# The first head group's maxima turned in two halves, with a reordered opening and the second bias as rounded rows

## The edit

The first group's maxima are negated, turned and written in two halves of two heads each: 7 maximum units are made ahead of slot 0 instead of 13, and slots 1 to 8 make two each instead of slots -1 and 1. The second half is written after the first six score units. In the opening the order on ScalarE, GpSimd and the DMA queue changes, one key tile is placed by VectorE, and the zeroing of the fourth group's keys goes from ahead of the slots to slot 1. The gate of batch 0 is placed one or two slots later from `rows_T` on, with a sixth hidden unit ahead of the end of attention. The product of the shares with the second bias, an FP32 matmul of 8 rows, becomes a rounded one over 128 rows that hold a high and a low part of both factors.

```diff
-AHEAD_FIRST = 13
-CATCH_UP = (-1, 1)
+AHEAD_FIRST = 7
+CATCH_UP = tuple(range(1, 9))
 SLOT_FIRST = -AHEAD_FIRST
 SLOT_ATTEND = UNITS * HEAD_SLOTS
 SB = 8
-BEFORE_END = (89, 92, 94, 95, 95)
+BEFORE_END = (88, 90, 91, 94, 95, 95)
 ROWS_BEFORE = 2
 STACKED_GROUPS = 2
-PLACED_ON_SCALAR = (0, 1)
+PLACED_BY_DMA = 3
 W_PIECES = 4
 LATE = 4
 ZERO_STEPS = (2, 1, GH, GH)
-WARM_UPS = 8
+WARM_UPS = 10
...
-        put(first + UNITS * GH - 1 - (AHEAD if gg else AHEAD_FIRST), "neg_max", gg)
-        put(first - (ROWS_BEFORE if gg else 1), "max_rows", gg)
-        put(first - (ROWS_BEFORE if gg else 1), "put_rows", gg)
+        if gg:
+            put(first + UNITS * GH - 1 - AHEAD, "neg_max", gg)
+            put(first - ROWS_BEFORE, "max_rows", gg)
+            put(first - ROWS_BEFORE, "put_rows", gg)
+        else:
+            for half in range(2):
+                done = next(slot for slot in range(SLOT_FIRST, SLOT_ATTEND) if UNITS * GH // 2 * (half + 1) - 1 in max_units(slot))
+                put(done, "neg_max", 0, half)
+                rows = UNITS * GH // 2 * half - 1
+                put(rows, "max_rows", 0, half)
+                put(rows, "put_rows", 0, half)
...
-            (82, ("first_scaled", 0)), (77, ("first_scaled", 1)), (83, ("rows_T",)),
-            (83, ("copy_rows",)), (82, ("split_rows",)), (86, ("logits",)), (85, ("copy_logits",)),
-            (87, ("logits_T",)), (87, ("less_max",)), (87, ("exp_logits",)), (87, ("find_top",)),
-            (89, ("place_shares",)), (91, ("weights_T",)), (91, ("copy_weights",)), (89, ("spread",))))
+            (82, ("first_scaled", 0)), (77, ("first_scaled", 1)), (84, ("rows_T",)),
+            (84, ("copy_rows",)), (82, ("split_rows",)), (86, ("logits",)), (87, ("copy_logits",)),
+            (89, ("logits_T",)), (87, ("less_max",)), (90, ("exp_logits",)), (87, ("find_top",)),
+            (89, ("place_shares",)), (93, ("weights_T",)), (93, ("copy_weights",)), (89, ("spread",)),
+            (94, ("share_high",)), (94, ("share_low",))))
...
-    put(s + 4, "biases_out", 0)
+    put(s + 10, "biases_out", 0)
...
+            (s + 30, ("share_high",)), (s + 32, ("share_low",))))
...
-    put(s + 40, "biases_out", 1)
+    put(s + 50, "biases_out", 1)
...
+            place_keys(0, PLACED_BY_DMA)
+            place_keys(1, 0)
+            write_stack(0, 1, (0, 1))
+            place_keys(1, 1)
+            write_stack(0, 1, (2,))
+            write_stack(0, 0)
+            place_keys(1, 2)
+            place_keys(1, 3)
...
-            G.memset(queries[DATA:P, STACKED_GROUPS:NG, :].bitcast(F32), 0.0).then_inc(queries_zeroed, 1)
-            pool.wait_ge(queries_zeroed, 1)
-            G.memset(lgT[:, :], 0.0).then_inc(lgT_set, 1)
-            pool.wait_ge(lgT_set, 1)
-            G.memset(queries[DATA:P, NG:B * NG, :].bitcast(F32), 0.0).then_inc(queries_zeroed, 1)
-            pool.wait_ge(queries_zeroed, 2)
...
+            pool.wait_ge(own_low_done, 2)
+            G.memset(queries[DATA:P, STACKED_GROUPS:NG, :].bitcast(F32), 0.0).then_inc(queries_zeroed, 1)
+            pool.wait_ge(queries_zeroed, 1)
+            G.memset(share_rows[:, :].bitcast(F32), 0.0)
+            G.memset(b2_rows[:, :].bitcast(F32), 0.0).then_inc(rows_zeroed, 1)
+            G.memset(lgT[:, :], 0.0).then_inc(lgT_set, 1)
+            pool.wait_ge(lgT_set, 1)
+            G.memset(queries[DATA:P, NG:B * NG, :].bitcast(F32), 0.0).then_inc(queries_zeroed, 1)
+            pool.wait_ge(queries_zeroed, 2)
...
+                data = slice(0, DATA if n < UNITS * GH else P)
                 for i, at in MAX_UNITS[u]:
                     mm = nc.tensor.matmul(max_bank(n)[1][:, at:at + P * (i + 1)],
-                                          queries[:, NG * b + g, P * i:P * i + P],
-                                          k_head[:, h, 0:P * (i + 1)], start=True, stop=True, skip_group_check=True)
+                                          queries[data, NG * b + g, P * i:P * i + P],
+                                          k_head[data, h, 0:P * (i + 1)], start=True, stop=True, skip_group_check=True)
...
-            def max_rows(n):
+            def max_rows(n, half=1):
                 b, g = divmod(n, NG)
-                pe.wait_ge(nm_done, NG * b + g + 1)
+                pe.wait_ge(nm_done, rows_count(n, half))
                 if n == 0:
                     pe.wait_ge(ident_r_set, 1)
-                take("M", (rows_put, NG * b + g + 1))
+                take("M", (rows_put, rows_count(n, half)))
...
-                    pe.wait_ge(rows_put, NG * b + g + 1)
+                    pe.wait_ge(rows_put, rows_count(NG * b + g, int(n > 0)))
+                if n == UNITS * GH // 2:
+                    pe.wait_ge(rows_put, rows_count(0))
...
-                pe.wait_ge(packed_loaded, 16)
-                pe.wait_ge(scT_copied, b + 1)
+                pe.wait_ge(b2_rows_set, 2)
+                pe.wait_ge(share_rows_done, b + 1)
                 for half in range(2):
                     at = slice(half * T // 2, (half + 1) * T // 2)
-                    mm = nc.tensor.matmul(y_half(b, half), packed[0:E, B2:B2 + C], scT[:, b, at], start=False, stop=False)
+                    mm = nc.tensor.matmul(y_half(b, half), b2_rows[:, :], share_rows[:, at], start=False, stop=False)
+                mm.then_inc(biases_done, 1)
...
-            def put_rows(gg):
-                act.wait_ge(mr_done, gg + 1)
+            def put_rows(gg, half=1):
+                act.wait_ge(mr_done, rows_count(gg, half))
+                if gg == 0 and half:
+                    act.wait_ge(st_done, UNITS * GH // 2)
...
+            def share_high(b):
+                act.wait_ge(scT_copied, b + 1)
+                act.wait_ge(rows_zeroed, 1)
+                if b:
+                    act.wait_ge(biases_done, b)
+                for at in (0, ROWS):
+                    A(share_rows[at:at + E, :], scT[:, b, :], ACT.Identity).then_inc(share_high_done, 1)
...
-            for n in range(2 * STACKED_GROUPS):
-                if n == 2:
-                    act.wait_ge(*stacked(0))
-                    act.wait_ge(row_of_set, 1)
-                    act.wait_ge(keys_zeroed[0], ZERO_STEPS[0])
-                    for j in PLACED_ON_SCALAR:
-                        A(k_head[:, j, :], high[:, KEYS[0], :].bitcast(F32), ACT.Identity,
-                          bias=one_rows[:, j:j + 1], scale=row_of[:, j:j + 1]).then_inc(keys_in[j], 16)
-                high_qk(n)
+            def place_keys(j):
+                act.wait_ge(*stacked(0))
+                act.wait_ge(row_of_set, 1)
+                act.wait_ge(keys_zeroed[0], 1)
+                A(k_head[:, j, :], high[:, KEYS[0], :].bitcast(F32), ACT.Identity,
+                  bias=one_rows[:, j:j + 1], scale=row_of[:, j:j + 1]).then_inc(keys_in[j], 16)
+            high_qk(0)
+            high_qk(1)
+            place_keys(0)
+            scale_queries(2)
+            scale_queries(3)
+            place_keys(2)
+            high_qk(2)
+            high_qk(3)
             for w in (1, 0):
                 split_own(0, w)
-            zero_keys(3)
             for slot in range(SLOT_FIRST, SLOT_END):
                 if 0 <= slot < SLOT_ATTEND:
                     exp_unit(slot)
+                if slot == 1:
+                    zero_keys(3)
...
-            V.tensor_copy(k_head[:, 2:GH, :], one_rows[:, 2:GH].unsqueeze(2).broadcast_to([P, 2, T])).then_inc(keys_zeroed[0], 1)
+            j = PLACED_BY_DMA
+            V.tensor_copy(k_head[:, j, :], one_rows[:, j:j + 1].broadcast_to([P, T])).then_inc(keys_zeroed[0], 1)
...
+            def bias_rows():
+                dve.wait_ge(packed_loaded, 16)
+                dve.wait_ge(rows_zeroed, 1)
+                b2 = packed[0:E, B2:B2 + C]
+                link(V.tensor_copy(b2_rows[0:E, :], b2))
+                V.tensor_tensor(b2_rows[ROWS:ROWS + E, :], b2, b2_rows[0:E, :].bitcast(F32), ALU.subtract).then_inc(b2_rows_set, 1)
+                V.tensor_copy(b2_rows[2 * ROWS:2 * ROWS + E, :], b2).then_inc(b2_rows_set, 1)
+            def share_low(b):
+                dve.wait_ge(share_high_done, 2 * b + 1)
+                V.tensor_tensor(share_rows[2 * ROWS:2 * ROWS + E, :], scT[:, b, :], share_rows[0:E, :].bitcast(F32),
+                                ALU.subtract).then_inc(share_rows_done, 1)
...
-            def neg_max(n):
+            def neg_max(n, half=None):
                 g = n % NG
-                dve.wait_ge(smax_done, UNITS * GH * (n + 1))
+                heads = slice(0, GH)
                 if n == 0:
+                    heads = slice(GH // 2 * half, GH // 2 * (half + 1))
+                    dve.wait_ge(smax_done, UNITS * GH // 2 * (half + 1))
                     dve.wait_ge(nmax_set, 1)
+                    if half:
+                        dve.wait_ge(mr_done, 1)
+                else:
+                    dve.wait_ge(smax_done, UNITS * GH * (n + 1))
                 if n >= 2:
-                    dve.wait_ge(mr_done, n - 1)
```

(39 more changed lines are left out.)

## The computation

```
scores = einsum('bqhd,bkhd->bhqk', q, k) * attn_scale[0]      # 16 heads of 8, 512 tokens, 128 channels
attn = softmax(where(mask, -inf, scores), axis=-1)            # mask in chunks of 64
x = layernorm(x + einsum('bhqk,bkhd->bqhd', attn, v).reshape(B, T, C) @ Wo.T + bo)
logits = x @ Wg                                               # 8 experts, the two largest shares, renormalised
h = relu(einsum('ebsd,edh->ebsh', x masked, W1) + b1)         # 256 hidden units each
y = sum over e of scores_e * (h_e @ W2_e + b2_e)
out = layernorm(x + y)
```

## Where the time went without the edit

| what | value |
|---|---|
| median of 3 runs | 176.44 us (175.0 to 178.12) |
| profiled execution, its time | 175.71 us |
| profiled execution, span of core 0 | 174.0 us |
| TensorE busy (matmul) | 153.0 us, 88% |
| VectorE busy | 110.7 us, 64% |
| ScalarE busy | 103.7 us, 60% |
| GpSimd busy | 57.4 us, 33% |
| exponentials of scores, ScalarE, 96 | 45.7 us |
| masked maxima, VectorE, 128 | 59.4 us |

### One profiled run, no edit

One profiled execution on the slowest core, in us unless ns is written; L12 is line 12 of the kernel. 1 busy time (PEld: TensorE's weight loads), 2 busy tenths in 40 slices (PEclk: granted clock), 3 DMA queues, 4 the chain that ended last, 5 costly groups with the idle time before them and its releaser, 6 DMA issues.

```text
span 174.0 us, 2915 instructions; the slowest of 8 cores (171.4 to 174.0 us)
## 1 busy us (share of the span) xinstructions
PE 153.0 (88%) x893; PEld 105.5 (61%) x893; DVE 110.7 (64%) x430; ACT 103.7 (60%) x203; POOL 57.4 (33%) x109
## 2 busy tenths in 40 slices
PE   6849989899989999788995879989999999999980
PEld 5548767566665656646663446537656656888850
DVE  5666988988788989485993250544844709844323
ACT  8687779667788766634766678213575445353211
POOL 7679408613448575130356113000300002200011
PEclk9987999999999999999999999999999999999998
DMA  1460585989519130000000001334400044470001
GB/s 32 152 145 11 170 251 165 309 209 240 150 25 265 46 93 0 0 0 4 0 2 0 0 4 38 100 122 152 80 0 0 2 97 146 140 167 0 0 0 60
DMA packets 8415, 14.69 MB, mean 84 GB/s; under 512 B 1456, under 2 KB 2736, under 8 KB 8144
## 3 DMA queue, kind: packets, MB, share of 16 engines
q1 hardware_dynamic: 8400, 14.51, 29.8%
HBM read 10.51 MB, written 3.70 MB: 82 GB/s over the span
## 4 chain that ended last, share of the span: by engine, by line
PE 62%; DVE 12%; ACT 7%; DMA 6%; issue 4%; POOL 1%; POOLq 0%; DVEq 0%; ACTq 0%
PE ps L888 10%; PE ps L785 9%; PE ps L756 8%; PE ps L800 7%; PE ps L914 7%; PE ps L919 6%; DMA sbc<-shares 6%; DVE ps L1207 5%; PE ps L730 3%; ACT queries L1046 2%; PE ps L926 1%; ACT probs L1056 1%; PE ps L739 1%; PE ps L841 1%; PE ps L769 1%
## 5 line engine op out<-in xcount | busy, mean ns | idle before, releaser
L1207 DVE CUSTOM_DVE_ANT_0 ps<-ps,neg 128x512 f32<-128x512 f32 (+3 forms) x128 | 59.4, 521 | 13.5 <-PE ps L756 13.3
L1056 ACT ACTIVATE probs<-ps 128x512 f32<-128x512 f32 (+1 forms) x96 | 45.7, 530 | 19.4 <-PE ps L785 19.3
L785 PE MATMUL ps<-queries,k_head 128*128 128x512 f32 (+3 forms) x128 | 38.1, 347 | 2.9 <-ACT queries L1046 2.9
L756 PE MATMUL ps<-k_head,queries 128*128 128x512 f32 (+3 forms) x128 | 37.8, 339 | 2.3 <-ACT k_head L1139 2.3
L631 POOL TENSOR_SCALAR_AFFINE_SELECT probs<-probs 128x128 f32<-128x128 f32 x64 | 24.7, 406 | 45.1 <-ACT probs L1056 37.0
L1096 ACT ACTIVATE hs<-ps,packed 128x512 f32<-128x512 f32 x32 | 22.0, 687 | 24.9 <-PE ps L888 24.6
L1316 DVE TENSOR_TENSOR hs<-hs,sbc 128x512 f32<-128x512 f32 x32 | 21.3, 688 | 24.4 <-DMA sbc<-shares 15.8
L785 PEld LDWEIGHTS ps<-queries,k_head 128*128 128x128 f32 x128 | 23.5, 188 | 17.7 <-ACT probs L1056 10.8
L666 POOL TENSOR_TENSOR rstd<-ve,minus_half 128x2 f32<-128x2 f32 (+1 forms) x6 | 6.0, 1005 | 57.4 <-DVE ve L1328 42.3
L756 PEld LDWEIGHTS ps<-k_head,queries 128*128 128x128 f32 x128 | 22.6, 194 | 3.9 <-DVE queries L1196 2.7
L800 PE MATMUL ps<-probs,v_aug 128*32 128x512 f32 (+3 forms) x256 | 23.2, 443 | 0.4 <-POOL probs L631 0.4
(11 more groups left out here) (140 smaller groups left out, 182.1 us busy)
## 6 DMA issues: line engine op xcount, KB each, us to landing
sbc<-shares SPq DMA_DIRECT2D x16, 256.0 KB, 3.9
stacks<-y1h SPq DMA_DIRECT2D x8, 256.0 KB, 3.5
k_head<-stacks SPq DMA_DIRECT2D x24, 48.0 KB
queries<-stacks SPq DMA_DIRECT2D x6, 192.0 KB, 3.3
stacks<-y1l SPq DMA_DIRECT2D x4, 256.0 KB, 4.0
sbc<-w_in SPq DMA_DIRECT2D x1, 1024.0 KB, 9.3
w<-w_in SPq DMA_DIRECT2D x1, 1024.0 KB, 5.8
wqk<-wqk_in SPq DMA_DIRECT2D x4, 128.0 KB, 3.2
```

The source lines that it names most:

```text
L756: mm = nc.tensor.matmul(max_bank(n)[1][:, at:at + P * (i + 1)], queries[:, NG * b + g, P * i:P * i + P], k_head[:, h, 0:P * (i + 1)], star ...
L785: mm = nc.tensor.matmul(score_bank(n)[:, at:at + T - P * i], k_head[:, GH * g + j, P * i:P * i + P], queries[:, NG * b + g, P * i:T], star ...
L1056: A(probs[:, gg % 2, j, at:at + width], score_bank(n)[:, 0:width], ACT.Exp).then_inc(exp_done, 1)
L1207: ins = V.tensor_tensor_reduce(scores, scores, neg[:, T - P * (i + 1):T], 1.0, MASKED, ALU.add, ALU.max, smax[:, GH * g + j, i:i + 1])
```

## On the chip

The kernel now needs 3.6% more time.

| what | before | after |
|---|---|---|
| median of 5 runs | 175.70 us | 182.22 us |
| ratio to before, 95% interval | | 1.0356 (1.0309 to 1.0402) |
| profiled execution, its time | 175.71 us | 181.77 us |
| span of its slowest core | 174.0 us | 180.1 us |
| span of its median core | 173.2 us | 176.6 us |

The kernel became 3.6% slower. One run of 187.93 us, in which one die ran at a lower clock, is left out of the ratio.

The account below looks back on a forecast made before the run. From the second head group's scores on, TensorE was taken as the main bound (88% of the span). Opening -1.3, bias -0.8, hidden unit -0.4 and later shares +0.3 sum to -2.2 us: 174.2 us, range 170.8 to 177.0.

Parts of the forecast that it names:

- The step on the first score: Opening: scores begin after 6 instead of 12 maximum units, so the first score comes near 18.9 us, 3.4 us earlier.
- The step on the first group's stretch: First head group: moved zeroing and a second row copy stretch it by about 2 us, leaving -1.3 us in the opening.
- The zeroing of the keys: First group on ScalarE: zeroing four key tiles, 2.55 us, moves from ahead of the first exponential to behind the second.
- The bias: End of the kernel: the second bias's product, 1.06 us on the chain, becomes two rounded matmuls of about 0.23 us: -0.8 us.
- The later shares and the sixth hidden unit ahead of the end of attention: Around attention's end: batch 0's shares transposed two slots later, +0.3 us; one more hidden unit ahead, -0.4 us.
- The rival named: ScalarE bounds the first group, +1 us; later shares hold up the spread, +1.5; against -0.8: 178.1 us; no separate chance.

## Looking back

### Why the prediction was wrong

It forecast 174.2 us (170.8 to 177.0), a gain within 2%; measured were 182.22 us against 175.70.

**What set the outcome.** The opening: the second head group's first exponential came at 36.23 us instead of 31.78 (median of the cores), and 4.44 us of this were still there halfway through attention, at exponential 60. The second group's start needs the maxima of two whole groups, 24 units, however early the first group's exponentials begin. On the slowest core of each kernel, VectorE made these 24 in 18.6 us with 13 units ahead, 2.7 us of it idle; with 7 ahead further units stood on TensorE behind scores, these waited for ScalarE, and the same 24 took 23.5 us: 2.2 us more of busy time, in which VectorE's negation was held by GpSimd, and 2.7 us more of waiting. With the halves alone undone, the second group came 2.7 us earlier; with the halves kept and only GpSimd's subtractions moved behind the first negation, 2.3 us earlier and the time fell to 179.55 us. The two overlap, as the negation of the whole group does not meet the subtractions. Undoing the halves, the late zeroing and the gate's new slots together brought the second group to 30.93 us and the time to 174.69 us.

TensorE's clock has a part in the 4.45 us: in the changed kernel the six cores on which it fell near 19 to 21 us began the second group at 36.0 to 36.4 us, the two on which it first fell near 28.7 us at 34.9 and 34.7 us. It is not the whole: with GpSimd's subtractions moved, the three cores without a fall ahead of the second group began it at 33.6 to 34.0 us, still some 2 us later than before.

**The step on the first score** (3.4 us earlier) had the direction right and missed the size: the first exponential came 2.05 us earlier, the first score 2.15 us (median of the cores). The two negation instructions took 1.25 and 1.22 us instead of 0.2 each, as they now fell under two GpSimd subtractions. With these moved the first exponential came 3.5 us earlier (18.12 against 21.59 us), so what six units of maxima are worth was sized well. That the forecast time of the first score, 18.9 us, was met (18.93 us) is luck: the row it started from, 22.36 us, is of a core whose clock had fallen near 12 us, 1.3 us behind the median of 21.08 us.

**The step on the first group's stretch** (about 2 us, so 1.3 us won in the opening) is the one that failed most. It summed the idle time of VectorE and ScalarE and the work added to each, as though each engine could fill its own gaps. The group stretched by 6.5 us, from 10.2 to 16.7 us between exponentials 0 and 12, while VectorE's busy time in the two windows from 20 to 32 us fell from 10.8 to 9.0 us. The limit was the order in which three engines wait for each other, which busy shares don't show; and GpSimd's subtractions, which hold the negation, were no term of the sum.

**The zeroing of the keys** was counted as a full 2.55 us on ScalarE behind the second exponential. With halves, putting it back ahead made the kernel no faster (182.94 us) and the second group 2.3 us later, since ScalarE then waited for a projection and the second negation met GpSimd. With whole groups it is worth its full size: 2.6 us at the second group, between the run with the halves alone undone (33.56 us) and the one with halves, zeroing and gate undone (30.93 us). The cost of one piece depended on the rest of the order.

**The bias** was right: 0.8 us forecast; on the chain its product takes 0.24 us instead of 1.06. Across the stretch that holds it the median core's distance to before falls by 1.03 us (from 4.47 to 3.44).

**The later shares and the sixth hidden unit ahead of the end of attention** were counted as +0.3 and -0.4 us. Together (-0.1 us) they were sized far too low and had the wrong sign: with the gate's slots and the hidden units put back the kernel took 179.02 us, 3.2 us less by the medians and 2.4 us less by the ratios to before; that run put both back, so they are not told apart by the time. VectorE's first scaling by the shares came 1.4 us later with the new slots (115.12 against 113.74 us, median). On VectorE the normalised result of attention stands behind such scalings, and TensorE waits for that result in one idle piece, 1.30 to 3.21 us on every core (before, on one of eight). On two of the eight cores in the profile the clock then fell to the 1.2 GHz level, which cost them 1.6 us more; the slowest core sets the time. The 4.45 us of the opening, less 1.03 us across the bias, with 3.2 us of the gate's slots, give 6.6 us; measured were 6.5. That it comes out so close is partly chance: on the median core the same sum, with 1.1 us for the gate's slots, gives 4.5 us where 3.4 were measured.

**The rival named** (slower, 178.1 us, by ScalarE in the first group and by the later spread) had the places right and one mechanism wrong: ScalarE's own work was not the limit of the first group, since relieving it of the zeroing gained nothing. The price of the spread was paid as TensorE's idle time and, on some cores, in its clock.

The Trainium skill, page "SBUF — State Buffer", section "Who interferes with whom", says that VectorE and GpSimd share one pair of ports as an exclusive lock, and that whoever starts second is blocked for the whole of the other's instruction, for a VectorE instruction of two SBUF inputs against a GpSimd one that reads SBUF, or one in a two-port mode. The trace agrees: both negation instructions, 0.17 to 0.20 us alone, ended within 0.1 us of the subtraction that they met.

Not tried: the halves with more units ahead or with the first group's rows in a bank of their own. The 2.2 us of the opening that moving GpSimd's subtractions did not give back are read from the waits of VectorE, which were all for TensorE's maximum matmuls; it isn't shown how they divide among the scores, the second half's rows and the projections.

### What to carry to other kernels

An earlier start of one stage is worth what it does to the stage that sets the pace: here that was the count of maxima up to the second group, and cutting the run-ahead to start exponentials early tied those maxima to a chain through three engines. Before moving work between engines' orders, look which short instruction of the critical chain will fall under a long one of GpSimd, and which idle piece of TensorE will grow: here the one was worth 2.3 us at the second group and the other some 3 us of the time. A slot that makes TensorE wait early for the gate can be worth keeping when work behind the attention waits for the shares; whether spreading the idle time helped the clock by itself is not shown.

### What the runs showed of the hardware

- An instruction of 8 elements a row on VectorE took 1.25 us on all eight cores beside a GpSimd subtraction of 512 elements, and 0.18 us without it.
- A fall of TensorE's clock to the 1.2 GHz level behind an idle piece cost a core 1.6 us: from the end of the piece near 120 us to the copy of batch 0's result the changed kernel took 26.97 to 27.01 us on the six cores without a fall, 28.66 and 28.55 us on the two with one. With the longer idle piece ahead of it the whole came to some 3 us: in the run with GpSimd's subtractions moved the cores without a fall there ended at 173.8 to 175.7 us, those with one at 177.3 to 177.6 us. The length of the piece did not decide alone: core 0 of the changed kernel idled 2.81 us without a fall, core 2 2.23 us with one. The Trainium skill, page "TensorE: Matmul & The Clock Gate", section "What's actually happening", says that the slow state is the default and activity releases it; the falls to 1.2 GHz behind idle pieces of 2.23 and 3.21 us agree.
- The opening's clock falls differ by core as well: in the changed kernel cores 3 and 5, whose clock first fell near 28.7 us, began the second group at 34.9 and 34.7 us, the six whose clock fell near 19 to 21 us at 36.0 to 36.4 us.
